# Combining the four corners of a fetched batch with three wide VectorE operations in the ring, without ScalarE

**Trace summary.** One profiled execution on the slowest core, in us unless ns is written; L12 is line 12 of the kernel. 1 busy time (PEld: TensorE's weight loads), 2 busy tenths in 40 slices (PEclk: granted clock), 3 DMA queues, 4 the chain that ended last, 5 costly groups with the idle time before them and its releaser, 6 DMA issues.

```text
span 509.1 us, 8150 instructions
## 1 busy us (share of the span) xinstructions
PE 414.8 (81%) x2846; PEld 300.2 (59%) x2846; DVE 291.5 (57%) x1116; ACT 220.5 (43%) x520; POOL 155.2 (30%) x168
## 2 busy tenths in 40 slices
PE   3974575689696779996999799797897797889997
PEld 2553343556472468664866686366756585776576
DVE  2750644844257478943169885645277887458222
ACT  2463434433255575341343753533343752643520
POOL 3116765302637322014246540005355320000000
PEclk9995656759598599996599999588798999999999
DMA  7569553589725322095234530068234320000000
GB/s 153 124 164 274 163 139 108 156 252 243 208 64 152 93 63 62 2 236 168 62 82 127 155 99 0 2 155 225 87 105 117 96 73 2 2 1 0 19 2 17
DMA packets 58264, 54.12 MB, mean 106 GB/s; under 512 B 42098, under 2 KB 50575, under 8 KB 58223
## 3 DMA queue, kind: packets, MB, share of 16 engines
q0 software_dynamic: 9216, 28.32, 19.8%
q1 hardware_dynamic: 48368, 25.23, 19.4%
q10 hardware_dynamic: 639, 0.05, 0.1%
HBM read 38.52 MB, written 15.06 MB: 105 GB/s over the span
## 4 chain that ended last, share of the span: by engine, by line
PE 63%; ACT 12%; DVE 7%; another core or an unknown queue 7%; issue 6%; DMA 2%; POOL 2%; ACTq 1%; DVEq 0%; POOLq 0%
PE bank L961 9%; PE bank L933 6%; PE bank L700 5%; PE bank L627 4%; PE bank L608 4%; PE bank L867 4%; PE bank L940 4%; PE bank L636 3%; PE bank L831 3%; PE bank L883 2%; PE bank L580 2%; ACT bank L1139 2%; DMA ring<-cells,cell 2%; PE bank L965 2%
## 5 line engine op out<-in xcount | busy, mean ns | idle before, releaser
L545 POOL DMA_INDIRECT ring<-cells,cell x144 | 142.4, 989 | 227.3 <-DVE cell L1421 69.6
L1447 DVE SCALAR_TENSOR_TENSOR bank<-ring,corner,bank 128x96 f32<-128x96 f32 x224 | 52.9, 312 | 24.8 <-ACT bank L1139 15.1
L1277 ACT ACTIVATE hid<-bank,b_up 128x288 f32<-128x288 f32 x72 | 32.1, 497 | 62.7 <-PE bank L940 55.3
L700 PE MATMUL bank<-w_dcn,shared 128*128 128x192 f32 x192 | 45.3, 379 | 16.8 <-ACT shared L1148 12.8
L961 PE MATMUL bank<-w_down,hid 128*128 128x192 f32 x288 | 53.3, 337 | 0.1
L700 PEld LDWEIGHTS bank<-w_dcn,shared 128*128 128x128 f32 x192 | 35.6, 215 | 25.6 <-ACT shared L1148 16.9
L961 PEld LDWEIGHTS bank<-w_down,hid 128*128 128x128 f32 x288 | 47.3, 194 | 5.1 <-issue 5.0
L933 PE MATMUL bank<-xfT,w_up 128*128 128x288 f32 x144 | 44.3, 431 | 5.5 <-ACT hid L1277 5.3
L608 PE MATMUL bank<-xt,w_stem 48*96 48x384 f32 x96 | 32.7, 763 | 8.4 <-ACT h L1102 4.5
L1139 ACT ACTIVATE bank<-ring,corner 128x96 f32<-128x96 f32 x112 | 31.4, 337 | 5.7 <-DMA ring<-cells,cell 5.6
L933 PEld LDWEIGHTS bank<-xfT,w_up 128*128 128x128 f32 x144 | 25.1, 193 | 14.1 <-ACT hid L1277 6.9
(11 more groups left out here) (187 smaller groups left out, 669.9 us busy)
## 6 DMA issues: line engine op xcount, KB each, us to landing
cells<-ring SPq DMA_DIRECT2D x16, 864.0 KB, 8.2
xs<-in_x_dram SPq DMA_DIRECT2D x28, 108.0 KB
ring<-cells,cell POOLq DMA_INDIRECT x144
w_down<-in_L_ffn_W_dram SPq DMA_DIRECT2D x3, 576.0 KB, 6.8
hid<-in_L_tok_dcn_w_dram SPq DMA_DIRECT2D x1, 1152.0 KB, 8.6
w_up<-in_L_ffn_W_dram SPq DMA_DIRECT2D x3, 384.0 KB, 3.4
out_dram<-y SPq DMA_DIRECT2D x8, 96.0 KB
w_up_rest<-in_L_ffn_W_dram SPq DMA_DIRECT2D x6, 96.0 KB, 4.0
```

Of the source, the lines that this page charges most:

```text
L545: pool.indirect_dma_start(ring[:, ring_slot(k), j, :], None, table[0:HALF_CELLS, :] if k < EARLY else table, bass.IndirectOffsetOnAxis(ap= ...
L700: mm = pe.matmul(tokens_out(t), samp[:, n % 2, i, :], w_dcn[:, CHUNKS * (k % QUADS) + i, :], start=(k % QUADS == 0 and i == 0), stop=(k % ...
L1277: act.activation(hid[:, e % 2, f, :], up_bank(g, n)[:, 0:TOK], ACT.Gelu, bias=b_up[:, n:n + 1]).then_inc(gelu_done, 1)
L1447: ins = dve.scalar_tensor_tensor(acc[:, k % 3, :, j, :] if c == 3 else part_sum, ring[:, ring_slot(k), j, C1 * c:C1 * (c + 1)].rearrange(" ...
```

**Starting point.**

| | before |
|---|---|
| time, median of 3 runs | 514.62 us (508.4 to 519.53) |
| the profiled execution, its own time | 510.95 us |
| its span | 509.1 us |
| mean granted TensorE clock | 0.859 |
| TensorE busy | 414.8 us, 81% |
| VectorE busy | 291.5 us, 57%, 1116 instructions |
| ScalarE busy | 220.5 us, 43%, 520 instructions |
| GpSimd busy | 155.2 us, 30% |
| chain that ended last | PE 63%, ACT 12%, DVE 7%, unknown queue 7% |

**Reference program.**

```python
        v00 = corner(y0, x0)
        v01 = corner(y0, x0 + 1)
        v10 = corner(y0 + 1, x0)
        v11 = corner(y0 + 1, x0 + 1)
        wy_ = wy[:, None]
        wx_ = wx[:, None]
        sampled = v00 * (1 - wy_) * (1 - wx_) + v01 * (1 - wy_) * wx_ + v10 * wy_ * (1 - wx_) + v11 * wy_ * wx_
        out = jnp.einsum('bckhw,ock->bohw', sampled, w.reshape(w.shape[0], C, KK))
```

**Change tried.** ScalarE's first corners and the running sums in the banks go. VectorE multiplies all 16 corners of a batch (4 columns x 4 corners x 96) by their weights in place in the ring, adds the upper half of each point's four to the lower half, and adds the two that are left into `acc`. The weights are stored in the order of the ring. Each of the three operations waits for the one before. `combined` now counts once a batch. GpSimd's waits in group 0 are for the landing of batch k - 2. Cut: hunks that only drop calls or declarations, or change the same count.

```diff
--- before.py
+++ after.py
@@ -270,17 +270,10 @@
         edges, table_in = sem("edges"), sem("table_in")
         pool_turns, dve_turns = sem("pool_turns"), sem("dve_turns")
 
-        IN_SBUF = 2
         SECOND_BANKS = (7, 4, 5, 6, 7, 5, 7, 4, 3, 2, 7, 4)
         RSQRT = 7
         MOMENTS = 7 + RSQRT
         EXPS, FEATS = 7, 5
-
-        def running(k):
-
-            if k < IN_SBUF:
-                return acc[:, k % 3, :, :, :]
-            return ps[k % 2][:, 0:CHUNKS * 128].rearrange("p (i j c) -> p i j c", i=CHUNKS, j=BATCH)
 
         def ring_slot(k):
 
...
@@ -505,7 +498,7 @@
             def pause(g, k):
 
                 if g == 0 and k >= 2:
-                    pool.wait_ge(first_corner, k - 1)
+                    pool.wait_ge(gathered[ring_slot(k - 2)], slot_done(0, k - 2))
                 elif g == 0:
                     return
                 elif k == 1:
...
@@ -519,9 +512,9 @@
                 elif k == 5:
                     pool.wait_ge(ln2_chain, (g - 1) * (2 * MOMENTS + 9) + 3 + MOMENTS)
                 elif k == 7:
-                    pool.wait_ge(combined, BATCH * (BATCHES * g + 3))
+                    pool.wait_ge(combined, (BATCHES * g + 3))
                 elif k == 8:
-                    pool.wait_ge(combined, BATCH * (BATCHES * g + 5))
+                    pool.wait_ge(combined, (BATCHES * g + 5))
 
             def gather(g):
                 pool.wait_ge(idx_ready, 2 * g + 1)
...
@@ -535,10 +528,10 @@
                     if k == EARLY:
                         pool.wait_ge(h_stored[1], 32 * (g + 1))
                     if k >= SLOTS:
-                        pool.wait_ge(combined, BATCH * (BATCHES * g + (k - SLOTS + 1)))
+                        pool.wait_ge(combined, (BATCHES * g + (k - SLOTS + 1)))
                     elif later(g):
                         last = max(i for i in range(BATCHES) if ring_slot(i) == ring_slot(k))
-                        pool.wait_ge(combined, BATCH * (BATCHES * (g - 1) + last + 1))
+                        pool.wait_ge(combined, (BATCHES * (g - 1) + last + 1))
                     pool.sem_inc(pool_turns, 1)
                     for j in range(BATCH):
                         col = BATCH * k + j
...
@@ -676,7 +669,7 @@
             def dcn_turn(g, k):
 
                 n = BATCHES * g + k
-                pe.wait_ge(combined, BATCH * (n + 1))
+                pe.wait_ge(combined, (n + 1))
                 if k >= 1:
                     pe.wait_ge(samp_evac, n)
                 elif later(g):
...
@@ -1127,19 +1120,6 @@
                     act.activation(h[:, half, first:first + 7:2, :], stem_bank(1, n)[0:C1, 0:4 * ROWS], ACT.Identity,
                                    bias=bn_bias[:, 0:1], scale=bn_scale[:, 0:1]).then_inc(bn_evac, 1)
 
-            def first_corners(g, k):
-                act.wait_ge(gathered[ring_slot(k)], slot_done(g, k))
-                if k >= IN_SBUF + 2:
-                    act.wait_ge(combined, BATCH * (BATCHES * g + k - 1))
-                elif k >= IN_SBUF:
-                    act.wait_ge(ht_odd, 6)
-                elif later(g):
-                    act.wait_ge(samp_mm, BATCHES * g)
-                for j in range(BATCH):
-                    ins = act.activation(running(k)[:, :, j, :], ring[:, ring_slot(k), j, 0:C1].rearrange("p (i c) -> p i c", c=32),
-                                         ACT.Copy, scale=corner[:, BATCH * k + j, 0, 0:1])
-                ins.then_inc(first_corner, 1)
-
             def samp_copy(g, k):
                 n = BATCHES * g + k
                 act.wait_ge(samp_mm, n + 1)
...
@@ -1160,12 +1140,6 @@
                 act.wait_ge(w_dcn_mm, u + 1)
                 act.activation(w_dcn[:, 2 * u:2 * u + 2, :], ps[5 + u % 3][:, 0:2 * C2].rearrange("p (n c) -> p n c", n=2),
                                ACT.Copy).then_inc(w_dcn_evac, 1)
-
-            def combine_start(g):
-
-                act.wait_ge(idx_ready, 2 * g + 2)
-                for k in range(IN_SBUF):
-                    first_corners(g, k)
 
             def last_pieces(g, k):
                 if k == 0:
...
@@ -1182,11 +1156,7 @@
             def combine(g, has_last):
                 if later(g):
                     act.wait_ge(out_mm, 6 * g)
-                for k in range(IN_SBUF, IN_SBUF + 2):
-                    first_corners(g, k)
                 for k in range(BATCHES):
-                    if IN_SBUF <= k < BATCHES - 2:
-                        first_corners(g, k + 2)
                     samp_copy(g, k)
                     if has_last and k == 0:
                         prob_exps(g - 1)
...
@@ -1200,8 +1170,6 @@
             def combine_first():
 
                 for k in range(BATCHES):
-                    if IN_SBUF <= k + 1 < BATCHES:
-                        first_corners(0, k + 1)
                     if 1 <= k <= 6:
                         stem_scaled(k - 1)
                     samp_copy(0, k)
...
@@ -1429,29 +1394,30 @@
                 hv = hat[:, :, :].rearrange("p (c x) k -> p c x k", x=2)
                 hy = hv[:, :, 0, :].unsqueeze(3).to_broadcast([128, COLS, 2, 2])
                 hx = hv[:, :, 1, :].unsqueeze(2).to_broadcast([128, COLS, 2, 2])
-                dve.tensor_tensor(corner[:, :, :, :], hy, hx, ALU.mult).then_inc(idx_ready, 1)
+                dve.tensor_tensor(corner[:, :, :, :].rearrange("p c x y -> p c y x"), hy, hx, ALU.mult).then_inc(idx_ready, 1)
                 chain.end()
 
             def combine(g, first, last):
 
-                chain = Chain(dve, comb_chain, g, 2 * BATCH * BATCHES, 2 * BATCH * first)
+                chain = Chain(dve, comb_chain, g, 2 * BATCHES, 2 * first)
+                dve.wait_ge(idx_ready, 2 * g + 2)
+                weights = corner[:, :, :, :].rearrange("p c x y -> p (c x y)")
                 for k in range(first, last):
-                    dve.wait_ge(first_corner, BATCHES * g + k + 1)
-                    for c in range(1, 4):
-                        for j in range(BATCH):
-                            if c > 1:
-                                chain.wait(2 * BATCH * k + BATCH * (c - 2) + j + 1)
-                            if c == 3 and j == 0 and (k > 2 or k == 2 and later(g)):
-                                dve.wait_ge(samp_mm, BATCHES * g + (k - 2))
-                            part_sum = running(k)[:, :, j, :]
-                            ins = dve.scalar_tensor_tensor(acc[:, k % 3, :, j, :] if c == 3 else part_sum,
-                                                           ring[:, ring_slot(k), j, C1 * c:C1 * (c + 1)].rearrange("p (i c) -> p i c", c=32),
-                                                           corner[:, BATCH * k + j, c % 2, c // 2:c // 2 + 1], part_sum,
-                                                           ALU.mult, ALU.add)
-                            if c < 3:
-                                chain.add(ins)
-                            else:
-                                ins.then_inc(combined, 1)
+                    pixels = ring[:, ring_slot(k), :, :]
+                    dve.wait_ge(gathered[ring_slot(k)], slot_done(g, k))
+                    every = pixels.rearrange("p j (c x) -> p (j c) x", c=4)
+                    chain.link(dve.tensor_tensor(every, every,
+                                                 weights[:, 4 * BATCH * k:4 * BATCH * (k + 1)].unsqueeze(2).to_broadcast([128, 4 * BATCH, C1]),
+                                                 ALU.mult))
+                    chain.link(dve.tensor_tensor(pixels[:, :, 0:2 * C1], pixels[:, :, 0:2 * C1], pixels[:, :, 2 * C1:4 * C1], ALU.add))
+                    if k > 2 or k == 2 and later(g):
+                        dve.wait_ge(samp_mm, BATCHES * g + (k - 2))
+                    elif later(g):
+                        dve.wait_ge(samp_mm, BATCHES * g)
+                    dve.tensor_tensor(acc[:, k % 3, :, :, :].rearrange("p i j c -> p j i c"),
+                                      pixels[:, :, 0:C1].rearrange("p j (i c) -> p j i c", i=CHUNKS),
+                                      pixels[:, :, C1:2 * C1].rearrange("p j (i c) -> p j i c", i=CHUNKS),
+                                      ALU.add).then_inc(combined, 1)
 
             def dcn_tokens(g, tiles):
                 for t in tiles:
```

More of the change, by code:

```diff
@@ L246, in build @@
         gathered = [sem(f"gathered{i}") for i in range(SLOTS)]
-        first_corner, comb_chain, combined = sem("first_corner"), sem("comb_chain"), sem("combined")
+        comb_chain, combined = sem("comb_chain"), sem("combined")
         samp_mm, samp_evac = sem("samp_mm"), sem("samp_evac")
@@ L618, in stem_rows @@
                             if later(g):
-                                pe.wait_ge(combined, BATCH * BATCHES * g)
+                                pe.wait_ge(combined, BATCHES * g)
                         elif g == 0 and u < 4:
@@ L1315, in _ @@
             act.wait_ge(feat_ready, 1)
-            combine_start(0)
             def step(g, has_last, has_next):
@@ L1342, in step @@
```

(2 more changed lines are left out.)

**Predicted.** TensorE and VectorE together were taken to bound the combining of groups 1 to 3, corner fetches group 0. Near 10 us off the chain less about 5 us lost gives 5 us gained, 514.6 to about 509 us, range 500 to 518.

**Outcome.** The edit cost 1.7% of the run time.

The changed kernel took 520.21 us in the median of 10 runs (513.1 to 528.12), the kernel before 514.56 us beside it; the ratio is 1.017 with a 95% interval of 1.010 to 1.025. The profiled execution took 518.95 us with a span of 517.1 us. So the change brought no gain, and the loss of 1.0 to 2.5% of the first comparison did not show in the second. Single runs of either program scatter by some 3%; a ratio compares the undisturbed runs alone, so it is not the quotient of the medians, and where nearly all runs of an experiment were disturbed none is given.

What follows compares the result with a forecast made beforehand.

Steps and rivals of the forecast that it cites:

- near 10 us off the path: All groups: removing 144 ScalarE activations takes 3 x 2.2 us (groups 1 to 3) and about 3 x 1.1 us (group 0).
- 5 us given back by a longer VectorE: All groups: longer VectorE work loses 1 to 2 us for each of groups 1 to 3 and 0.5 us in group 0.
- VectorE's time a batch: Combining, each batch: three dependent wide operations take 3.35 us with gaps instead of 2.78 us, 0.57 us more.
- 1 to 2 us lost in each of groups 1 to 3 by the longer VectorE: Combining of groups 1 to 3: added VectorE work mostly fills idle time, and 1 to 2 us a group are lost.
- 2.2 us gained in each of groups 1 to 3 because eight activations of ScalarE leave the path: Groups 1 to 3, before each stage's first sample copy: eight ScalarE activations leave the chain, 2.2 us gained a group.
- 1.1 us gained a batch in group 0 because GpSimd no longer waits for ScalarE: Group 0: GpSimd's next fetch no longer waits for a batch's four activations, 1.13 us each, about 3 x 1.1 us gained.
- strongest way to the other side: Wide operations reading two SBUF streams, or GpSimd's fetches, become slower by 25%: 0.8 us more a batch, 528 us; slower had 0.10.

Runs made afterwards that it cites:

- Groups 1 to 3 alone: The kernel before with the three wide operations and no first corners in groups 1 to 3, group 0 as before: 517.27 us, ratio 1.001 (0.997 to 1.004).
- group 0 alone: The kernel before with only group 0 changed (wide operations, no ScalarE, landing wait), timed twice: 521.18 us beside 518.33, 522.05 beside 516.83, no ratio.

**Why the prediction was wrong.**

The prediction was a gain of 5 us to 509 us, from near 10 us off the path and 5 us given back by a longer VectorE. Measured were 520.2 us beside 514.6 us, ratio 1.017 (1.010 to 1.025), and in a second comparison 0.999 (0.994 to 1.005): no gain. The main cause is that in groups 1 to 3 the three wide operations make VectorE set the pace of the combining, which makes each group's combining stage 0.8 to 4.8 us longer and takes back what the removal of ScalarE's work gives ahead of it. In group 0 the wide operations hold GpSimd's fetches up. VectorE's share of the chain that ended last rose from 7 to 25%, GpSimd's from 2 to 8%.

The stage from a group's first sample copy (ScalarE's copy of the first combined batch) to the last 24 products of the convolution shows it, in us:

| | group 1 | group 2 | group 3 |
|---|---|---|---|
| small operations, four traces | 27.1 | 28.0 | 26.4 |
| three wide operations, four traces | 27.9 | 32.4 to 32.8 | 29.5 to 30.4 |
| wide, with the multiply halved, one trace | 27.1 | 28.0 | 26.1 |

The first row is from the kernel before, from it with one wait of group 0 changed, and from two traces of a kernel with wide operations in group 0 only; they agree to 0.01 us. The second is from two traces of the changed kernel, from it with group 0's weights in a bank, and from a kernel with wide operations in groups 1 to 3 only. With the multiply cut to half (0.8 us less a batch) the stages are as short as with the small operations, VectorE's share of the chain fell to 6%, and the kernel took 502.4 us, 0.976 of the kernel before (0.970 to 0.982). VectorE waited for no fetch in these groups, so it is its own work that counts.

- **VectorE's time a batch: right.** 3.35 us were forecast with the gaps; the three operations take 1.75, 0.97 and 0.57 us, against 2.78 us for the twelve small ones.
- **1 to 2 us lost in each of groups 1 to 3 by the longer VectorE: this step failed, the term was too small.** By the table the stages grew by 0.8 to 0.9, 4.4 to 4.8 and 3.1 to 4.0 us. Behind group 3 another 1.4 to 2.9 us came: TensorE, waiting for VectorE, was busy 2.0 of 4 us, its granted clock fell to 0.58 to 0.64, and the next 24 products took 2.19 us instead of 1.23. With idle products put ahead of its waits the clock stayed at 1.00 and they took 1.23 us. Trace by trace that is 10.6 to 12.2 us together, where 3 to 6 us were counted.
- **2.2 us gained in each of groups 1 to 3 because eight activations of ScalarE leave the path: this step gained nothing in the end.** They did leave it: in group 3 the first sample copy comes 8.1 us after the first combining operation instead of 12.4. But the rest of the stage is 4.0 us longer, and the stage as a whole takes 38.5 us instead of 38.8. Before, VectorE had idle time there (1.3 and 0.7 us ahead of two batches, waiting for ScalarE), which the longer operations fill. With ScalarE doing the 144 activations again as idle work the changed kernel took 517.9 us, 1.010 of the kernel before (1.002 to 1.017), no longer than without.
- **1.1 us gained a batch in group 0 because GpSimd no longer waits for ScalarE: this step failed too.** In the trace of the kernel before GpSimd waited for ScalarE ahead of only four of seven batches (3.1, 1.5, 4.0 and 0.6 us, where 0.3 us stands ahead of every fetch), and the second and third of these waits lie behind gaps of 4.5 and 4.9 us in which ScalarE itself stood still. The 1.13 us read from the chain led on to ScalarE's next activations and not to a fetch. First fetch to attention fell by 1.6 us, not 3.3. The wide operations read two operands from SBUF, and a fetch that begins during the multiply takes 1.98 us instead of 0.94, one that begins during the last addition 1.28 us, so that a batch needs 6.4 us where four fetches need 5.0. With the weights in a bank the multiply was as long and the fetch beside it took 0.94 us; those beside the first addition took up to 1.5 us, and the batch 5.7 us. The prediction named this hold-up as its strongest way to the other side, but gave a loss of over 2% a chance of only 0.10, and put the cost on VectorE; in group 0 it falls on the fetches. (Its 20 us on top of 509 would also be 529, not 528.)
- **The wait itself was no loss to be won back.** With only that wait changed in the kernel before, the fetches ended 7 us sooner, but the attention of group 0 came 5.5 us later, and the kernel took 523.0 us, ratio 1.019 (1.011 to 1.027): ScalarE then had gaps of 11.6, 4.2 and 3.6 us with no recorded releaser while the fetches ran. In the changed kernel there are no such gaps. That it is the hold-up of its fetches that keeps them away is a guess, as they were also missing with the multiply halved (5.6 us a batch) and present with the weights in a bank (5.7 us).
- **TensorE's clock was left out of the sum.** In the two traces TensorE is busy 12.5 us longer for the same 2846 matmuls. The part behind group 3 comes from the change, as said. The rest is not shown to: the `kv` products of group 2 took 7.95 us instead of 4.66 of busy time, but they took 7.95 us also in the kernel before with nothing changed but a wait in group 0.

What stays open: whether the change costs anything at all beyond gaining nothing. Groups 1 to 3 alone gave 1.001 (0.997 to 1.004), group 0 alone gave medians 0.5 and 1.0% up without a usable ratio, and the whole gave 1.017 once and 0.999 once. How much was gained ahead of the first sample copies no pair of traces tells, since that part of group 3 differed by 6.4 us between two kernels whose group 3 is the same. Open is also what ScalarE waits for in its gaps.

**What to carry to other kernels.**

Work taken from one engine on the path is worth what the next fullest engine leaves free: in a stage where VectorE was busy 28.0 of 34 us, a removal of 2.2 us from ScalarE with 4.6 us added to VectorE comes out at nothing, so take the larger of the two needs and do not subtract one from the other. An engine that waits for the new limit can lose clock as well (here up to 2.9 us behind group 3). Before small operations with one operand in a bank are merged into wide ones that read two from SBUF, look at what GpSimd issues beside them, and price the hold-up (here 1.4 us a batch). A difference of 8 us between two single traces of a kernel whose runs scatter by 15 us is no breakdown of the difference between their medians. A short stage, timed in every trace in which it is the same code, can be: here it repeated to 0.01 us with the small operations and to 0.9 us with the wide ones.

**What was not expected of the hardware.**

- A GpSimd indirect fetch of 0.94 us grew to as much as 2.26 us beside a VectorE multiply of 1.75 us with both inputs in SBUF, and stayed at 0.94 us beside the same multiply with one input in a bank. VectorE's multiply took 1.75 us either way. Small operations do it too: in the kernel before, one fetch took 3.37 us beside the twelve operations (2.85 us) of a batch whose running sum lies in SBUF.
- With fetches issued back to back at 1.25 us, ScalarE stood still for 19.3 us in three gaps, and TensorE for 20.1 us, with nothing recorded that it waited for; at 1.6 us a fetch on average (6.4 us for four) there were none over 1 us in the same stage. The pace alone does not decide: at 1.4 us a fetch they were there in one kernel and not in another.
- TensorE, busy 2.0 of 4 us while it waited for VectorE, had a granted clock of 0.58 to 0.64 in the stretch behind that, in each of four traces; in the seven others it was busy 3.5 to 4.0 us at the same place, and the clock stayed at 1.00.
- Twelve small operations of 96 elements, each 0.31 us by itself, overlap to 0.23 us each (2.78 us a batch), while three wide dependent ones of 2688 elements together take 3.28 us. Merging the operations made VectorE slower, since each small one multiplied and added in one pass over its 96 elements (1152 in all), and the wide ones go over all 16 corners once to multiply and over the halves again to add.
